# A graph-transformer layer on one core: a layer's joints and its last stage rearranged, with an FFN bias added as a one-row product

### What is the reference?

```python
xn = layernorm(x)
h = relu(gat(xn, W1 -> 8 heads x 128) + b1)         # softmax over each node's edges
g = log_softmax(gat(h, W2 -> 8 heads x 64) + b2)
o = relu(q k^T * scale) v                            # 8 heads x 64, no softmax
m = layernorm(o) * gamma + beta @ w_out + b_out
x = x + g + m
n = layernorm(x)
p = softmax(n @ router.T); the top 2 of 64 experts, each with room for 512 rows
y = gelu(n @ w1.T + b1) @ w2.T + b2                  # the same weights for all experts
out = x + y * sum(p of the chosen experts that had room)
```

### Which lines change?

Four places, and the bias. (1) `attend` makes the first head's exponents for tiles 0, 1, 2 and 4, adds their log counts and takes tile 0's exponential; `gat_sums` of layer 1 starts with these as done. Query and key rows move to single tiles for that, two of them per ScalarE copy split in two. (2) `second_scores` and `second_layer` become one block; the first head's score row is spread as soon as it is made. (3) At the end of `gat_sums` VectorE takes four of the last head's ten results; in layer 2, ahead of that head's totals, it adds bias, maxima, residual and statistics for the 448 columns of the seven earlier heads. (4) The last stage then handles 64 columns, normalises on VectorE in lots of 2 and 8 tiles, takes the router's probabilities ahead of all gelus, puts `positions` ahead of all output products, and halves the warm-up. The bias `b2` enters as a product of a row of ones with one row of `b2`, accumulated in PSUM, and the result reads PSUM.

```diff
+class Opened:      # attend, layer 1's first head
+    MADE, ADDED, WEIGHTS, BY_DMA = (0, 1, 2, 4), (0, 2, 4), (0,), (1,)
 ...
 # gat_sums, DVE
-            for j in range(LA):
-                exponents(0, 0, j)
+            if READY:
+                dve.sem_inc(exponents_ready, READY)
+                dve.sem_inc(logits, len(opened.ADDED))
+            for j in range(READY, LA):
+                exponents(0, 0, j, 1 + (READY > 0 and j + 1 in opened.MADE))
 ...
+            if ffn:
+                rows_without_last_head()
             inverse_totals(H - 1, 1)
+            for d in range(2 * PB, T):
+                dve.tensor_scalar(result_of(PAIRS - 1, 1, d), p_o[1][b][0:R, at:at + C], inv[:, d:d + 1], None, ALU.mult)
+            def rows_without_last_head():
+                part = slice(0, f.early)
+                dve.wait_ge(last_loaded, 32 * T + 48)
+                for d in range(T):
+                    dve.wait_ge(sums_out, H * T + d + 1)
+                    last = dve.tensor_tensor_reduce(out=f.x1[:, d, part], in0=f.x1[:, d, part], in1=f.gnn_bias[:, part], ...)
+                for d in range(T):
+                    last = dve.tensor_tensor(f.mix[:, d, part], f.mix[:, d, part], f.x1[:, d, part], ALU.add)
+                for d in range(T):
+                    last = dve.bn_stats(f.stat[:, d, 0, :], f.mix[:, d, part])
 ...
 # second_layer, TensorE: one block, in this order
+            for k in range(K):
+                turn(k)
+            late_heads_back()
+            for b in range(3):
+                score_rows(b)
+            spread_first_row()
+            score_columns()
 ...
 # residual_and_ffn
+    LOTS = (GROUPS[0], (T - 8, T))
-    WARM_UP, BETWEEN = 20, 16
+    WARM_UP = 10
 # product(t)
+                pe.matmul(p_h[t % RING][0:R, :], one_row[:, :], f.b2b[0:1, :], start=True, stop=False)
                 for m in range(KF):
-                    last = pe.matmul(..., start=m == 0, stop=m == KF - 1)
+                    last = pe.matmul(..., start=False, stop=m == KF - 1)
 # DVE
+                dve.tensor_scalar(xn[t % RING], mix[:, t, :], mv[:, t, 0:1], rstd[:, t:t + 1], ALU.subtract, ALU.mult)
-            def plus_bias(t):
-                dve.tensor_tensor(yb[t % RING], p_h[t % RING][0:R, :], f.b2b[:, :], ALU.add).then_inc(y_out, 1)
-                dve.scalar_tensor_tensor(fin[t % RING], yb[t % RING], gate[:, t:t + 1], mix[:, t, :], ALU.mult, ALU.add)
+                dve.scalar_tensor_tensor(fin[t % RING], p_h[t % RING][0:R, :], gate[:, t:t + 1], mix[:, t, :], ALU.mult, ALU.add)
 # TensorE, after the turns, router and hidden(1, m)
+            positions()
             for m in range(KF):
                 hidden(2, m)
-            for t in range(RING):
-                product(t)
-            positions()
-            for t in range(RING, T):
+            for t in range(T):
                 product(t)
 # ScalarE, after the exponentials of all rows
+            probabilities(0, 0, T - 4)
+            probabilities(1, T - 4, T)
+            act.activation(ls_logs[:, :], ls_sums[:, :], ACT.Ln)
+            for g in range(NG):
+                gelu(g)
```

More of the change, by code:

```diff
@@ L41, in new, with keep @@
         return self.held[-1]
+    def keep(self, name):
+        return self.nc.alloc_semaphore(name)
     def begin_at(self, value, *sems):
@@ L482, in keep_qk @@
                 act.wait_ge(qk_done, 4 * u + r + 1)
-                act.activation(QK[:, 2 * r:2 * r + 2, u * P2:(u + 1) * P2],
-                               p_qk[r % 2][:, 0:2 * P2].rearrange("p (m n) -> p m n", m=2), ACT.Copy).then_inc(qk_out, 1)
+                for j in range(2):
+                    last = act.activation(QK[2 * r + j][:, u * P2:(u + 1) * P2], p_qk[r % 2][:, j * P2:(j + 1) * P2], ACT.Copy)
+                last.then_inc(qk_out, 1)
             def keep_h1(t, n):
@@ L794, in attend @@
     SHIFTS, SHIFT_AT = ((0, 4), (4, 8), (8, T)), 40
-    LOGS = [UNITS - 2 * T + 2 * t for t in range(T)]
+    LOGS = [UNITS - 2 * T + 7 * t // 4 for t in range(T)]
     SLOT = [(16 * d) // 7 - 9 for d in range(DOUBLE)]
@@ L825, in attend @@
         nm, cols = sb("neg_max_1", [R, T, H]), sb("shift_columns_1", [R, T, H, 2])
-        rows, tiny, minus_big = shift_rows[1][0:2 * H, 0, :], sb("tiny", [R, 1]), sb("minus_big", [R, 1])
+        small = sb("tiny_and_minus_big", [R, 2])
+        rows, tiny, minus_big = shift_rows[1][0:2 * H, 0, :], *(small[:, i:i + 1] for i in range(2))
         p_s = [ps(f"p_scores{i}", [R, BANK]) for i in range(4)]
@@ L847, in attend @@
         mask_stored = [sem(f"mask_stored{i}") for i in range(2)]
+        first_made, first_added = ({j: sem(f"first_{n}{j}") for j in of} for n, of in (("exponents", opened.MADE), ("log_counts", opened.ADDED + opened.BY_DMA)))
+        logs_scaled, first_weights = sem("count_logs_scaled"), sem("first_weights")
         s.sems.clear_old()
@@ L880, in _ @@
             for i in range(2):
[L881 removed]
+                sp.wait_ge(heads_stored[i], 16 * len(range(i, STEPS - 1, 2)))
                 sp.wait_ge(mask_stored[i], 32 * (T // 2))
@@ L920, in _ @@
                 pool.wait_ge(x_stored[i], 16 * (T // 2))
+            for j in opened.BY_DMA:
+                pool.wait_ge(first_added[j], 16)
         @block.scalar
@@ L969, in _ @@
                     log(LOGS.index(n))
-            heads_out(UNITS // JJ - 1)
+            for j in opened.WEIGHTS:
+                act.wait_ge(first_added[j], 1)
+                act.activation(QK[j][0:R, :], QK[j][0:R, :], ACT.Exp, bias=as2[:, j, 0:1]).then_inc(first_weights, 1)
+            act.wait_ge(first_weights, len(opened.WEIGHTS))
         @block.vector
@@ L1049, in at_step @@
                         scale_log(t)
+                for j in opened.MADE_AT.get(d, ()):
+                    first_exponents(j)
+                for j in opened.ADDED_AT.get(d, ()):
+                    first_log_counts(j)
             self_loops(0)
@@ L1210, in gat_sums @@
         if first:
-            h1_dram, pair0, w2, W2 = first
+            h1_dram, pair0, w2, W2, last_heads, opened = first
             h1_loaded, w2_loaded = sem("h1_loaded"), sem("w2_loaded")
             s.sems.begin_at(16, *rows_loaded)
+            READY = 3
+            assert opened.MADE[:READY] == tuple(range(READY))
+            EARLY = opened.BY_DMA
         else:
+            READY, EARLY = 0, ()
             mix_dram, gnn_bias, ffn_b1, ffn_b2, f, ident, cols = ffn
@@ L1265, in _, with exponents @@
             LINKS = NB
-            def exponents(u, i, j):
+            def exponents(u, i, j, made=1):
                 h = 2 * u + i
@@ L1294, in pair @@
                     for j in range(T):
-                        if j + LA < T:
+                        if first and i == 0 and READY and j + LA in opened.MADE:
+                            pass
+                        elif j + LA < T:
                             exponents(u, i, j + LA)
@@ L1298, in pair @@
                             exponents(u + i, 1 - i, j + LA - T)
-                        if j in BY_VECTOR:
+                        if j in BY_VECTOR and not (first and i == 0 and READY and j in opened.ADDED):
                             plus_log_count(h, j)
@@ L1309, in _, with pair @@
             pair(PAIRS - 1, last=True)
+            if ffn:
+                rows_without_last_head()
             inverse_totals(H - 1, 1)
+            own = W if BOTH else 0
+            dve.wait_ge(inv_ready, H)
+            for d in range(2 * PB, T):
+                b, at = d // PB, d % PB * OW + own
+                dve.tensor_scalar(result_of(PAIRS - 1, 1, d), p_o[1][b][0:R, at:at + C], inv[:, d:d + 1], None, ALU.mult).then_inc(sums_out, 1)
         @block.gpsimd
         def _(pool):
-            with pool.Fori(0, PAIRS) as u:
+            def pair(u, first=False):
                 for i in range(2):
                     for j in BY_DMA:
+                        if first and i == 0 and j in EARLY:
+                            continue
                         pool.wait_ge(exponents_ready, (2 * u + i) * T + j + 1)
@@ L1319, in _, with exp @@
                         pool.dma_start(p[j], logs[:, j, :], accum_op=ALU.add).then_inc(added[j], 16)
+            if READY:
+                pair(0, first=True)
+            with pool.Fori(1 if READY else 0, PAIRS) as u:
+                pair(u)
         @block.scalar
         def _(act):
-            def exp(h, j):
-                if j in BY_DMA:
+            def exp(h, j, first=False):
+                if j in EARLY:
+                    if not first:
+                        act.wait_ge(added[j], 16 * h)
+                elif j in BY_DMA:
                     act.wait_ge(added[j], 16 * (h + 1))
@@ L1339, in pair @@
                     for j in range(T):
-                        exp(2 * u + i, j)
+                        if not (first and i == 0 and READY and j in opened.WEIGHTS):
+                            exp(2 * u + i, j, first and i == 0)
```

(203 more changed lines are left out.)

325 lines of the change are left out of this document (134 added, 191 removed).

### What did one profiled run look like?

How to read it: one execution, slowest core, us unless ns; L and a number is a source line. 1 busy time by engine, 2 the same in 40 slices (tenths; PEclk the granted TensorE clock), 3 DMA queues, 4 the chain that set the end, 5 groups by cost and what they waited for, 6 DMA issues and landing times. The chain is left out here.

```text
span 1083.2 us, 17878 instructions
## 1 busy us (share of the span) xinstructions
PE 1007.0 (93%) x6765; PEld 759.4 (70%) x6765; DVE 837.6 (77%) x1180; ACT 494.3 (46%) x781; POOL 242.0 (22%) x331
## 2 busy tenths in 40 slices
PE   5999899998999999948999998999978999998796
PEld 4766566655566666648999998344448999998563
DVE  4539788605479996589999982599999999993945
ACT  1212212224466666845767674111115766675542
POOL 3020202003235884421112110011002112210040
PEclk9999999998999999979999999899988999999889
DMA  7210201007164100379999983455519999994003
GB/s 244 79 39 24 73 20 58 20 28 252 53 176 115 55 18 29 118 167 246 217 232 202 223 185 90 147 150 141 146 45 233 213 196 196 216 247 93 1 1 95
DMA packets 44268, 137.62 MB, mean 127 GB/s; under 512 B 7182, under 2 KB 12734, under 8 KB 41402
## 3 DMA queue, kind: packets, MB, share of 16 engines
q0 software_dynamic: 15728, 62.57, 28.3%
q1 hardware_dynamic: 25684, 68.73, 20.6%
q10 hardware_dynamic: 2794, 5.50, 1.5%
HBM read 65.77 MB, written 19.81 MB: 79 GB/s over the span
## 5 line engine op out<-in xcount | busy, mean ns | idle before, releaser
L1371 PE MATMUL p_sums<-h,work 125*125 x1400 | 159.3, 276 | 4.7 <-ACT work L1328 4.7
L1371 PEld LDWEIGHTS p_sums<-h,work 125*125 125x125 f32 x1400 | 158.0, 190 | 5.0 <-issue 5.0
L1371 PE MATMUL p_sums<-h,counts_then_work 125*125 x1400 | 157.3, 274 | 1.6 <-ACT counts_then_work L1328 1.6
L1371 PEld LDWEIGHTS p_sums<-h,counts_then_work 125*125 125x125 f32 x1400 | 155.9, 188 | 1.8 <-issue 1.8
L959 ACT ACTIVATE relu_scores<-p_scores 125x500 f32<-125x500 f32 x200 | 103.3, 593 | 80.5 <-PE p_scores L1086 80.5
L1328 ACT ACTIVATE counts_then_work<-counts_then_work,a_src_times_slope 125x1250 f32<-125x1250 f32 x80 | 106.7, 1336 | 69.0 <-DMA counts_then_work<-weights_then_logs 38.2
L1328 ACT ACTIVATE work<-work,a_src_times_slope 125x1250 f32<-125x1250 f32 x80 | 104.6, 1333 | 52.9 <-DVE work L1277 40.8
L1272 DVE SCALAR_TENSOR_TENSOR work<-weights_then_shift_rows,a_src_times_rest 128x1250 f32<-128x1250 f32 x80 | 118.6, 1516 | 5.0 <-POOLq L46 4.8
L1272 DVE SCALAR_TENSOR_TENSOR counts_then_work<-weights_then_shift_rows,a_src_times_rest 128x1250 f32<-128x1250 f32 x80 | 118.6, 1512 | 0.3
L1086 PE MATMUL p_scores<-qk 64*125 64x250 f32 x800 | 100.6, 391 | 3.3 <-PEq L689 2.8
L1100 PE MATMUL p_heads<-relu_scores,v 125*64 125x250 f32 x800 | 95.4, 380 | 0.0
(11 more groups left out here) (286 smaller groups left out, 1402.3 us busy)
## 6 DMA issues: line engine op xcount, KB each, us to landing
counts_then_work<-weights_then_logs POOLq DMA_DIRECT2D x48, 625.0 KB, 8.4
weights_then_shift_rows<-shift_rows SPq DMA_DIRECT2D x16, 1250.0 KB, 7.1
work<-weights_then_logs POOLq DMA_DIRECT2D x32, 625.0 KB, 8.2
weights_then_logs<-a_src_rows SPq DMA_DIRECT2D x8, 625.0 KB, 14.7
h_rows<-weights_then_logs SPq DMA_DIRECT2D x10, 451.5 KB
counts_then_work<-a_src_rows SPq DMA_DIRECT2D x7, 625.0 KB, 6.5
h<-h_rows SPq DMA_DIRECT2D x3, 1128.8 KB
weights_x<-in_L_mix_w_qkv ACTq DMA_DIRECT2D x3, 1024.0 KB, 16.8
```

What stands on the lines that cost most here:

```text
L1371: last = pe.matmul(p_o[i][d // PB][0:R, d % PB * OW:(d % PB + 1) * OW], p[j][0:R, d * R:(d + 1) * R], values, start=j == 0 and d % PB == 0 ...
```

### What were the times without the change?

| | |
|---|---|
| median of 3 runs (lowest to highest) | 1082.46 us (1080.91 to 1087.48) |
| the profiled execution: its time, its span | 1084.86 us, 1083.2 us |
| busy: PE, PEld | 1007.0 us (93%), 759.4 us (70%) |
| busy: DVE, ACT, POOL | 837.6 us (77%), 494.3 us (46%), 242.0 us (22%) |

### Did it help?

Faster: a run takes 0.87% less time than it did.

The kernel after takes 1076.2 us (median of 7 runs, 1071.85 to 1077.74), the one before 1083.3 us beside it (1080.91 to 1088.75): a ratio of 0.9913, 95% interval 0.989 to 0.9936. It is faster by about 9 us, or 0.9%, where 20 us were forecast.

The account below looks back on a forecast made before the run. The kernel was taken as a chain of stages that cannot overlap, so wins at a joint go straight to the end. First joint 8, second joint with evacuation 9, last stage 3: 20 us off, 1062 us, range 1047 to 1076.

Parts of the forecast that it names:

- The first joint: From `attend` to layer 1, where TensorE stood still for 13.8 us: having tile 0's weights ready was to take 8 us off.
- The second joint: Before the row maxima of layer 2: one block with the score row spread at once was to take 8 us off.
- the shared evacuation: At the last head of layer 1, results taken out by two engines: 1 us more off.
- The last stage: After layer 2's sums: less VectorE work ahead of the router, against output products lengthened to about 26 us; net 3 us off.
- totals that came 4.3 us late: End of layer 2: moved VectorE work was to end some 7 us after TensorE and delay the last totals.
- The strongest way to the other side: Last stage: late totals and TensorE cooling to half clock double the output products' 26 us, about 1090 us; chance of slower 0.04.

### Why was the prediction wrong, and where it was right?

**Main cause.** The two joints win some 13 us, and the bias product on TensorE gives back what the rebuilt last stage would have won. With the bias alone put back on VectorE the kernel took 0.9766 of the time before (0.9744 to 0.9787), about 25 us less; as changed it took 0.9913, about 9 us less. The bias product costs some 16 us by these ratios. (Two kernels run side by side, both with the rest of the change, give 13.7 us: 1062.13 with the bias on VectorE, 1075.83 with it on TensorE and a longer warm-up.) In the traces ten output products take 29.7 us with it and 17.3 without, on an engine that nothing else holds up: 12.3 us. The other 3 to 4 us match where a stretch at half clock fell in the two executions (1012 to 1028 us in the changed kernel, ahead of any bias product, and over the smaller first group's products in the other); no run shows that the bias moves it, so these stay open. The clock is not the main cause: with the old, longer warm-up put back TensorE ran that stretch at full clock in the trace, the ten products still took 29.7 us, and the kernel took 0.9903 of the time before, the same within the noise.

**The first joint: right.** 8 us were forecast from having the first tile's weights ready. TensorE began layer 1's sums 10.4 us earlier, lost 2.1 at the fourth tile's DMA, as feared, and ended them 8.7 us earlier. Of the 5.3 us that TensorE still waits, some 2.3 are not the block's entry, as the prediction had it, but VectorE, which adds the last log counts and only then takes out the last attention result.

**The second joint: too large.** 8 us and 1 for the shared evacuation were forecast from ten microseconds in which VectorE was busy 1.8 us. It gave 5.9 in all. The window was read as the price of the joint, but it began at 685 us, and the score rows were still being formed until 688.4, which the merged block does as well. What merging could take out was the 7.0 us from the end of the score row to the first maximum, of which 1.8 remain. With the old last stage behind the new joints the kernel took 0.9885 of the time before, so the joints and the shared evacuation together brought 12.5 us, not 17.

**The last stage: wrong, and the step that failed.** "Net I take 3 us off" set 15 us of VectorE work saved ahead of the router, and 6.7 us of additions saved behind it, against output products that lengthen to about 26 us, as if the two could be traded. They lie on different engines, one behind the other. VectorE's saving did arrive at the gates: counted from the end of layer 2's sums, the last logits came after 40.1 us instead of 50.7 and the gates after 52.4 instead of 68.4, in spite of totals that came 4.3 us late (7 were forecast). But from there only TensorE's work counts, and it runs without a break from the last router product to the end. The first output product began 57.0 us after the sums, where it had begun after 57.3: 8.7 us of hidden products, which the old kernel made before its last router products, now came behind them, partly at half clock, so the lead did not reach the products. Then 29.7 us of output products, all behind the last hidden product, replaced 19.0 us in which four had run while the gates were still being formed. That is 10.7 us more, and all that the early gates won back was the end behind the last product, 3.6 us instead of 8.3. The size was also too small: 2.96 us each, not 2.6. The stage became 5.7 us longer in the traces, where it was to become 3 us shorter.

**The strongest way to the other side** said that a cooling TensorE would double the output products. In the changed kernel they ran at full clock. It did happen, to three of ten, in the profiled execution of the kernel before with the bias product put in by itself; that kernel was 12.5 us slower than before.

**The old tail was read by the wrong engine.** VectorE's 1.45 us for each result (0.69 to add, 0.74 to gate) ended the old kernel, which made the addition look like the thing to remove. It ended there with four products done before the gates were ready. Once the gates are early, TensorE's 1.76 us per product is the slower pace, and VectorE's addition no longer costs time: with the addition back, VectorE still waited 8.6 us for products. The rebuilt last stage by itself is then worth about 13 us (0.9766 against 0.9885 with the old one).

### What carries over to other kernels?

Before moving work from one engine to another, ask which engine sets the pace after the rest of the change, not before it: the same edit that frees the other waits can make the receiving engine the bottleneck. A sum of savings over two engines is not a saving; list the work of each engine from the first point where it runs without a break. And take the worth of a joint as the time from the last useful result on one side to the first useful work on the other, not as the idle share of a window.

### What did the runs show of the hardware?

A product over one row costs as much as one over 128: the profile's records take 638 ns for one row against 618 ns for 128 rows, both of 512 fp32 columns, and on the chain two records over one row take 1.05 us and four over 128 rows 1.91 us. The Trainium skill says so for a related size (TensorE: Matmul & The Clock Gate, Why this matters for your kernels: "K=32 single mm = same time as K=128"); the trace agrees, down to one row. The addition on VectorE that it replaced took 0.69 us for 125 x 512, less than the 1.23 us that the product added to each tile. Gating straight out of PSUM took 750 ns, out of SBUF 743 before and 752 with the addition back, so the place of the operand made no difference here.

The granted clock of TensorE did not fall at the same place in kernels that differ little in the last stage. In the changed kernel it was 0.50, the lower of its two levels, from about 1012 to 1028 us, which begins 27 us after layer 2's sums; with the bias on VectorE from about 1002 to 1008 us, which begins 16 us after them; with the longer warm-up put back it was 1.00 from about 1000 us to the end. In the changed kernel TensorE had been busy for 2.66 of the 4.0 us up to 1010 us and then without a pause before it fell. With the bias product alone in the kernel before, a wait of 2.9 us after products that had run at full clock was followed by some 17 us at half. When it falls in a given execution stays open.
